# Attention pooling over 200 keys on eight cores: one opening transfer, biases ahead of octet 0's heads, octet 0's layer 2 ahead of octet 1's heads

## The chip, the cores and the metric

The kernel runs on the eight NeuronCores of one Trainium2 chip. Each core takes 256 of the 2048 batch rows, and the cores exchange nothing. The metric is the device time of one launch, in microseconds, of the slowest core.

## What is computed

For each batch row with a query of 64 numbers and 200 keys of 64 numbers, a small network gives each key a score; a softmax over the valid keys turns the scores into weights, and the output is the weighted sum of the keys with the query behind it.

```python
din_all = jnp.concatenate([q, keys, q - keys, q * keys], axis=-1)     # 256 wide
h = jax.nn.relu(jnp.einsum('btd,dh->bth', din_all, W1) + b1)          # 80 wide
h = jax.nn.relu(jnp.einsum('btd,dh->bth', h, W2) + b2)                # 40 wide
logits = jnp.einsum('btd,dh->bth', h, W3) + b3
mask = (jnp.arange(T)[None, :] < seq_len[:, None])[:, None, :]
scores = jnp.where(mask, jnp.transpose(logits, (0, 2, 1)), MASK_VAL)
scores = jax.nn.softmax(scores, axis=-1)
out = jnp.squeeze(jnp.matmul(scores, keys), axis=1)
return jnp.concatenate([out, query], axis=-1)
```

Everything is in float32.

## The kernel before

A core's 256 batch rows are cut into 32 octets of eight: four pairs of two rows, the two sides of a pair lying on partitions 0 to 63 and 64 to 127. Since the query of a row is fixed, the first layer is folded: its weights on the keys become `w_own = w_prod * query + (w_k - w_diff)` for each pair, and its weights on the query become a bias, `w_query` (`w_q + w_diff`) times the query. VectorE (DVE) makes `w_key` (L593), `w_query` (L601) and the own weights of octets 0 and 1 (L597); GpSimd (POOL) makes those of all later octets (L269, L274), up to six octets ahead.

The 80 hidden units are split into 64 ("heads") and 16 ("tails"). Per octet TensorE (PE) does

- `layer1_heads` (L345): eight matmuls into two banks of PSUM, `head_ps` (for octet 0 two banks of `pair_ps`);
- `layer1_tails` (L353): four matmuls into `tail_ps`;
- `layer2_heads` (L379) and `layer2_tails` (L387): eight and four matmuls that add up in `pair_ps`;
- `layer3` (L401): four matmuls into `out_ps`, for two octets (a group) together;
- `share_out` (L414), from step 5 on: softmax numerators of an earlier octet, spread over the partitions, with which VectorE pools the keys (L654).

ScalarE (ACT) and VectorE take the results out: ReLU of the heads, one side each (`heads`, L503 and L608), ReLU of the tails (`tails_out`, L511) and of layer 2 (`layer2_out`, L520 and L524) on ScalarE. There is one set of head banks, so the heads of octet g wait until both ReLUs of octet g - 1 are done:

```python
if g >= 2:
    pe.wait_ge(h1_act, g)
    pe.wait_ge(h1_dve, g)
```

The order on each engine is written out by hand. PE's loop does at each step the heads of octet `step`, layer 2 of octet `step - 1`, layer 3 of octet `step - 2` and the tails of octet `step`. ScalarE does at each step layer 2's output of octet `step - 2`, the tails' of `step - 1` and the heads' of `step`. The last three groups are pooled at the end by matmuls (`pool_part`, L449).

The biases are made once: `biases` (L325, L328) multiplies `w_query` by all queries, and ScalarE adds b1 (L559 `head_bias`, L561 `tail_bias`). No ReLU of octet 0 can start before that.

All loads stand on one queue, SyncE's (SP). Ahead of the loop are: `first` (into `w`: three parts of W1 and the queries of two octets), keys of octet 0, `second` (into `q`: the fourth part of W1, biases, all queries), keys of octet 1, `third` (into `w2`), keys of octet 2, `rest` (into `c`) and `lengths`; then the keys of later octets, six ahead of PE. While the first loads travel, PE runs three matmuls on zeros (`WARM_UPS`, L316).

Of the kernel before, what the change touches and what calls it, by code (L numbers as in the profile page):

```python
# [6 lines left out]
INT32 = mybir.dt.int32  # L7
# [3 lines left out]
CORES = 8  # L11
# [18 lines left out]
WARM_UPS = (512, 512, 256)  # L30
# [10 lines left out]
W1_AT, EARLY_AT = 0, 3 * WCOLS  # L41
FIRST = EARLY_AT + FIRST_OWN * PAIRS
W1_Q_AT, BIAS_AT = 0, WCOLS
QUERY_AT = BIAS_AT + 3
SECOND = QUERY_AT + OCTETS * PAIRS
W2_AT, W2T_AT = 0, H2_PAD
THIRD = W2T_AT + SIDES * H2_PAD
# [5 lines left out]
REST = TURN_AT + PAIRS * MOST * SIDES  # L53


def build(nc, keys_t, key_rows, first, second, third, rest, lengths, pooled_out, late_out, query_out):
    ctx = ExitStack()
    with ctx:
# [6 lines left out]
        def sem(name):  # L65
# [5 lines left out]
        q = sbuf("q", [128, SECOND])  # L71
        w2 = sbuf("w2", [128, THIRD])
        c = sbuf("c", [128, REST])
        idle = sbuf("idle", [128, 512])
# [10 lines left out]
        len_i = sbuf("len_i", [128, GROUPS], INT32)  # L85
# [17 lines left out]
        w1_k, w1_diff, w1_prod = (w[:, W1_AT + n * WCOLS:W1_AT + (n + 1) * WCOLS] for n in range(3))  # L103
        q_early = w[:, EARLY_AT:FIRST].rearrange("p (g n) -> p g n", g=FIRST_OWN)
        w1_q = q[:, W1_Q_AT:BIAS_AT]
        b1_head, b1_tail, b2_col = (q[:, BIAS_AT + n:BIAS_AT + n + 1] for n in range(3))
        q_all = q[:, QUERY_AT:SECOND].rearrange("p (g n) -> p g n", g=OCTETS)
        w2_head = w2[:, W2_AT:W2T_AT]
        w2_tail = w2[:, W2T_AT:THIRD]
# [5 lines left out]
        turn = c[:, TURN_AT:REST]  # L115
# [6 lines left out]
        first_in, second_in, third_in, rest_in, lengths_in = (  # L122
            sem(n) for n in ("first_in", "second_in", "third_in", "rest_in", "lengths_in"))
# [3 lines left out]
        w1_ready = sem("w1_ready")  # L127
        bias_done = sem("bias_done")
# [96 lines left out]
        def _(sp):  # L225
# [35 lines left out]
        def _(pool):  # L261
            pool.wait_ge(first_in, 16)
            pool.wait_ge(second_in, 16)
# [14 lines left out]
            def lengths_to_float():  # L278
                pool.wait_ge(lengths_in, 16)
                nc.gpsimd.tensor_copy(len_f[:], len_i[:]).then_inc(len_ready, 1)  # L280
# [16 lines left out]
            for g in range(FIRST_OWN, OCTETS):  # L297
                if g % 2 == 0:
                    wait(pool, pieces_ready, g // 2 - SHARE_LAG + 2)
                own_weights(g)  # L300
                if g == FIRST_OWN + 2:
                    nc.gpsimd.memset(turned[:], 0.0).then_inc(turned_zero, 1)
                if g == FIRST_OWN + 3:
                    lengths_to_float()
                    mask(0)
                    shares()
                    mask(1)
                if g > FIRST_OWN + 3 and g % 2 == 0:
                    mask(g // 2 - 1)
# [3 lines left out]
        def _(pe):  # L313
            pe.wait_ge(idle_ready, 1)
            for n, columns in enumerate(WARM_UPS):
                nc.tensor.matmul((out_ps, tail_ps)[n % 2][:, 0:columns], idle[:, 0:128], idle[:, 0:columns],  # L316
                                 start=True, stop=True)

            def biases():
                pe.wait_ge(w1_ready, 2)  # L320
                pe.wait_ge(second_in, 16)
# [38 lines left out]
            def layer2_heads(g):  # L360
# [3 lines left out]
                if g == 0:  # L364
                    pe.wait_ge(third_in, 16)
                    pe.wait_ge(bias_ready, 2)
# [16 lines left out]
            def layer2_tails(g):  # L383
                pe.wait_ge(tail_ready, g + 1)
                for p in range(PAIRS):
                    rows = slice(QUAD * p, QUAD * (p + 1))
                    last = nc.tensor.matmul(bank_of(p)[:, 0:T], w2_tail[rows], tails[rows, g % TAIL_SLOTS],  # L387
                                            start=False, stop=True, skip_group_check=True)
                last.then_inc(h2_done, 1)
# [64 lines left out]

            for step in range(OCTETS):
                layer1_heads(step)
                if step == 0:
                    biases()
                if step >= 1:
                    layer2_heads(step - 1)  # L460
                    layer2_tails(step - 1)
                if SHARE_LAG <= step < SHARE_LAG + SHARED:
                    share_out(step - SHARE_LAG)
                if step < LAST:
                    if step >= 2:
                        layer3(step - 2)
                    layer1_tails(step)
                else:
# [26 lines left out]
        def _(act):  # L495
# [61 lines left out]
            act.wait_ge(second_in, 16)  # L557
# [243 lines left out]
```

## Time and profile before

| what | us |
| --- | --- |
| median of three runs | 115.02 |
| the three runs | 112.1, 126.98, 115.02 |
| the profiled execution | 112.38 |
| its slowest core, first to last instruction | 110.5 |
| its other cores | 109.4 to 110.4 |
| TensorE busy on the slowest core | 104.7 |
| VectorE and ScalarE busy, each | 83.3 |
| GpSimd busy | 71.7 |

The profiled execution's 112.38 us hold the span of 110.5 us and 1.88 us around it. A profile of one execution has a row per instruction or run of instructions: when it began, how long it took, and what released it when the engine had been idle. A busy time is a share of the whole span; the opening, the long middle and the end have limits of their own, so each is read by itself.

### The profile page before, as it was taken

The page shows a single profiled execution, that of the slowest core. Times are in us where ns is not written, and L with a number is a line of the kernel's source. Part 1 is how long each engine was busy: PE and PEld are TensorE (multiplying, and loading weights), DVE is VectorE, ACT ScalarE, POOL GpSimd, SP SyncE. Part 2 cuts the span into 40 slices and gives each one's busy share as a digit, 9 for nine tenths or more (in the row PEclk, how much of TensorE's full clock was granted, in tenths as well). Part 3 has the DMA queues.
Part 4 walks back from the last instruction along what each step waited for, and adds up shares of the span by engine and source line. Part 5 has one row for each costly group of instructions (what it writes and reads, how often), then busy time and mean ns, then how long its engine had stood idle before and what let it go on. Part 6 is the DMA issues. An engine that isn't in the chain of part 4 may idle for free.

```text
span 110.5 us, 5187 instructions; the slowest of 8 cores (109.4 to 110.5 us)
## 1 busy us (share of the span) xinstructions
PE 104.7 (95%) x2046; PEld 66.5 (60%) x2046; DVE 83.3 (75%) x368; ACT 83.3 (75%) x229; POOL 71.7 (65%) x84
## 2 busy tenths in 40 slices
PE   4969997999999999999999999999999999999991
PEld 2336664666556666666666666666666665665860
DVE  1453225778998888998888898888888988877451
ACT  5036875979697979899797979797979889695451
POOL 0029999989896959595959778695959598000000
PEclk9999999999999999999999999999999999999999
DMA  3899997556444344445455444444443566640023
GB/s 83 205 277 260 310 322 226 149 148 159 120 125 139 122 125 141 140 147 150 155 148 154 151 153 137 115 126 117 142 141 133 142 196 208 205 177 10 0 71 97
DMA packets 6546, 16.93 MB, mean 153 GB/s; under 512 B 974, under 2 KB 2126, under 8 KB 6222
## 3 DMA queue, kind: packets, MB, share of 16 engines
q1 hardware_dynamic: 6522, 16.60, 50.8%
q8 instruction: 16, 0.26, 1.1%
q14 instruction: 8, 0.07, 0.2%
HBM read 16.09 MB, written 0.51 MB: 150 GB/s over the span
## 4 chain that ended last, share of the span: by engine, by line
PE 87%; DMA 6%; DVE 3%; issue 1%; SPq 1%
PE head_ps L345 23%; PE pair_ps L379 20%; PE pair_ps L387 15%; PE out_ps L401 13%; PE tail_ps L353 9%; DMA keys<-keys_t 6%; PE pair_ps L449 3%; PE pair_ps L414 2%; DVE product L654 1%; DVE pieces L637 1%; PE head_ps L428 1%; DVE rest_of L630 1%; SPq L231 0%; SPq L227 0%; PE tail_ps L441 0%
## 5 line engine op out<-in xcount | busy, mean ns | idle before, releaser
L654 DVE CUSTOM_DVE_ANT_0 product<-pair_ps,keys 128x200 f32<-128x200 f32 x104 | 31.8, 363 | 7.4 <-PE pair_ps L414 7.4
L269 POOL TENSOR_TENSOR w_scaled<-w,q 128x384 f32<-128x384 f32 x30 | 24.9, 830 | 19.1 <-DVE pieces L637 11.7
L274 POOL TENSOR_TENSOR w_own<-w_scaled,w_key 128x384 f32<-128x384 f32 x30 | 30.5, 1016 | 2.4
L520 ACT ACTIVATE h<-pair_ps,q 128x200 f32<-128x200 f32 x60 | 22.4, 424 | 11.6 <-PE pair_ps L387 11.6
L345 PE MATMUL head_ps<-keys,w_own 64*64 64x200 f32 x496 | 28.5, 342 | 1.6 <-DMA keys<-keys_t 0.9
L379 PE MATMUL pair_ps<-h,w 64*64 64x200 f32 x512 | 27.9, 330 | 0.1
L608 DVE TENSOR_SCALAR h<-head_ps,head_bias 128x200 f32<-128x200 f32 x62 | 23.4, 419 | 5.7 <-PE head_ps L345 5.6
L503 ACT ACTIVATE h<-head_ps,head_bias 128x200 f32<-128x200 f32 x62 | 23.2, 425 | 3.6 <-PE head_ps L345 1.6
L345 PEld LDWEIGHTS head_ps<-keys,w_own 64*64 64x64 f32 x496 | 16.0, 132 | 12.9 <-issue 10.1
L379 PEld LDWEIGHTS pair_ps<-h,w 64*64 64x64 f32 x512 | 19.5, 132 | 3.0 <-issue 0.7
L387 PE MATMUL pair_ps<-tails,w 32*128 32x200 f32 x256 | 20.0, 380 | 0.0
L524 ACT ACTIVATE h<-pair_ps,q 128x400 f32<-128x400 f32 x30 | 17.9, 595 | 0.1
L401 PE MATMUL out_ps<-h,c 128*32 128x200 f32 x256 | 17.5, 345 | 0.0
L353 PE MATMUL tail_ps<-keys,w_own 128*32 128x200 f32 x256 | 16.8, 334 | 0.0
L387 PEld LDWEIGHTS pair_ps<-tails,w 32*128 32x128 f32 x256 | 10.2, 183 | 9.1 <-issue 8.8
L292 POOL TENSOR_SCALAR penalty<-c,len_f 128x200 f32<-128x200 f32 x16 | 15.4, 965 | 0.1
L511 ACT ACTIVATE tails<-tail_ps,tail_bias 128x200 f32<-128x200 f32 x32 | 13.6, 424 | 0.0
L353 PEld LDWEIGHTS tail_ps<-keys,w_own 128*32 128x32 f32 x256 | 8.0, 110 | 2.8 <-issue 0.5
L401 PEld LDWEIGHTS out_ps<-h,c 128*32 128x32 f32 x256 | 5.2, 108 | 7.2 <-issue 6.9
L654 DVE DVE_READ_ACCUMULATOR2_ANT pooled<- 128x1 f32 x104 | 8.7, 83 | 0.0
L619 DVE SCALAR_TENSOR_TENSOR out_ps<-c,len_f,out_ps 128x200 f32<-128x200 f32 x16 | 6.8, 427 | 2.3 <-POOL penalty L292 1.9
L414 PE MATMUL pair_ps<-pieces,share_pieces 32*128 32x200 bf16 x104 | 6.9, 244 | 0.1
(57 smaller groups left out, 66.1 us busy)
## 6 DMA issues: line engine op xcount, KB each, us to landing
keys<-keys_t SPq DMA_DIRECT2D x32, 400.0 KB, 3.7
rows<-key_rows SPq DMA_DIRECT2D x3, 800.0 KB
late_out<-pooled_late SPq DMA_DIRECT2D x2, 128.0 KB, 2.0
w<-first SPq DMA_DIRECT2D x1, 148.0 KB, 2.4
c<-rest SPq DMA_DIRECT2D x1, 145.0 KB, 6.9
late_out<-pooled_late SPq DMA_DIRECT2D x2, 64.0 KB, 1.6
q<-second SPq DMA_DIRECT2D x1, 113.5 KB, 4.6
w<-third SPq DMA_DIRECT2D x1, 96.0 KB, 5.8
```

Source lines behind the costliest of these rows:

```text
L269: nc.gpsimd.tensor_tensor(w_scaled[:], w1_prod[:, None, :].broadcast_to(shape), q_all[:, g, :, None].broadcast_to(shape), ALU.mult).then_i ...
L274: nc.gpsimd.tensor_tensor(w_own[:, g % OWN_SLOTS], w_scaled[:], w_key[:, None, :].broadcast_to(shape), ALU.add).then_inc(own_step, 1)
L345: last = nc.tensor.matmul(head_banks(g)[HALF * r:HALF * (r + 1), s, T * col:T * (col + 1)], w_own[side, g % OWN_SLOTS, p, 0:HEAD], keys[si ...
L353: last = nc.tensor.matmul(tail_ps[QUAD * p:QUAD * (p + 1), 0:T], w_own[:, g % OWN_SLOTS, p, HEAD:WCOLS], keys[:, g, p], start=True, stop=True)
L379: nc.tensor.matmul(bank_of(2 * r + col)[HALF * s:HALF * (s + 1), 0:T], w2_head[half], h1[half, g % H1_SLOTS, s, col], start=True, stop=Tru ...
L387: last = nc.tensor.matmul(bank_of(p)[:, 0:T], w2_tail[rows], tails[rows, g % TAIL_SLOTS], start=False, stop=True, skip_group_check=True)
L401: last = nc.tensor.matmul(out_ps[QUAD * p:QUAD * (p + 1), 0:T], w3[:, o], h2[:, g % H2_SLOTS, p], start=o == 0, stop=o == MOST - 1)
L503: last = nc.scalar.activation(h1[:, g % H1_SLOTS, 0, col], head_banks(g)[:, 0, T * col:T * (col + 1)], ACT.Relu, bias=head_bias[:, 0, g, c ...
L520: nc.scalar.activation(h2[:, g % H2_SLOTS, p], bank_of(p)[:, 0:T], ACT.Relu, bias=b2_col).then_inc(h2_ready, 1)
L524: nc.scalar.activation(slot[:, :, 1], pair_ps[:, 2:4, 0:T], ACT.Relu, bias=b2_col).then_inc(h2_ready, 1)
L608: last = nc.vector.tensor_scalar(h1[:, g % H1_SLOTS, 1, col], head_banks(g)[:, 1, T * col:T * (col + 1)], head_bias[:, 1, g, col:col + 1], ...
L654: last = nc.vector.tensor_tensor_reduce(out=product[:, g % 2, p], in0=shared(p), in1=keys[:, g, p], scale=1.0, scalar=0.0, op0=ALU.mult, o ...
```

## The change

The four loads of constants at the opening become one, `first`, in front of all keys: four parts of W1, the biases, all queries, W2 and two columns that mark the sides. `lengths` moves into `rest`. `w2_tail` is now made from W2's tail rows by two ScalarE copies, scaled by the side columns. PE warms up with three matmuls of 256 columns, does the biases, one more warm-up, and then the loop, in which octet 0's layer 2 stands behind octet 0's tails, ahead of octet 1's heads. ScalarE takes octet 0's layer 2 out ahead of octet 1's heads. On GpSimd the first mask is made after octet 3's weights instead of octet 5's, and the memset of `turned` moves from octet 4 to octet 7.

```diff
-WARM_UPS = (512, 512, 256)
+WARM_UP, WARM_UPS = 256, 3
...
             sp.dma_start(w[:], first).then_inc(first_in, 16)
-            load_keys(0)
-            sp.dma_start(q[:], second).then_inc(second_in, 16)
-            load_keys(1)
-            sp.dma_start(w2[:], third).then_inc(third_in, 16)
-            load_keys(2)
+            for g in range(3):
+                load_keys(g)
             sp.dma_start(c[:], rest).then_inc(rest_in, 16)
-            sp.dma_start(len_i[:], lengths).then_inc(lengths_in, 16)
...
                 own_weights(g)
-                if g == FIRST_OWN + 2:
-                    nc.gpsimd.memset(turned[:], 0.0).then_inc(turned_zero, 1)
-                if g == FIRST_OWN + 3:
+                if g == FIRST_OWN + 1:
                     lengths_to_float()
                     mask(0)
+                if g == FIRST_OWN + 2:
                     shares()
+                if g == FIRST_OWN + 3:
                     mask(1)
+                if g == FIRST_OWN + 5:
+                    nc.gpsimd.memset(turned[:], 0.0).then_inc(turned_zero, 1)
...
-            for n, columns in enumerate(WARM_UPS):
-                nc.tensor.matmul((out_ps, tail_ps)[n % 2][:, 0:columns], idle[:, 0:128], idle[:, 0:columns],
-                                 start=True, stop=True)
+            def warm_up():
+                nc.tensor.matmul(tail_ps[:, 0:WARM_UP], idle[:, 0:128], idle[:], start=True, stop=True)
...
             def layer2_tails(g):
+                if g == 0:
+                    pe.wait_ge(w2_ready, SIDES)
                 pe.wait_ge(tail_ready, g + 1)
...
+            for _ in range(WARM_UPS):
+                warm_up()
+            biases()
+            warm_up()
+
             for step in range(OCTETS):
                 layer1_heads(step)
-                if step == 0:
-                    biases()
-                if step >= 1:
+                if step >= 2:
                     layer2_heads(step - 1)
                     layer2_tails(step - 1)
...
                     layer1_tails(step)
+                    if step == 0:
+                        layer2_heads(0)
+                        layer2_tails(0)
...
-            act.wait_ge(second_in, 16)
+            act.wait_ge(first_in, 16)
+            for s in range(SIDES):
+                nc.scalar.activation(w2_tail[:, s], w2t_in, ACT.Copy, scale=of_side[:, s:s + 1]).then_inc(w2_ready, 1)
             act.wait_ge(bias_done, 1)
...
             for step in range(OCTETS):
-                if step >= 2:
+                if step >= 3:
                     layer2_out(step - 2)
                 if step >= 1:
                     tails_out(step - 1)
+                if step == 1:
+                    layer2_out(0)
                 heads(step)
...
             nc.vector.tensor_tensor(w_key[:], w1_k, w1_diff, ALU.subtract).then_inc(w1_ready, 1)
+            nc.vector.tensor_tensor(w_query[:], w1_q, w1_diff, ALU.add).then_inc(w1_ready, 1)
             dve.wait_ge(w1_ready, 1)
             for g in range(FIRST_OWN):
                 for p in range(PAIRS):
-                    nc.vector.scalar_tensor_tensor(w_own[:, g, p], w1_prod, q_early[:, g, p:p + 1], w_key[:],
+                    nc.vector.scalar_tensor_tensor(w_own[:, g, p], w1_prod, q_all[:, g, p:p + 1], w_key[:],
                                                    ALU.mult, ALU.add).then_inc(first_own, 1)
-                if g == 0:
-                    dve.wait_ge(second_in, 16)
-                    nc.vector.tensor_tensor(w_query[:], w1_q, w1_diff, ALU.add).then_inc(w1_ready, 1)
```

TensorE, from octet 0's heads to octet 2's, before. `pair_ps<-keys` are octet 0's heads, `pair_ps<-q` and `out_ps<-q` the biases, `tail_ps` the tails, `pair_ps<-h` and `pair_ps<-tails` layer 2:

```order
L345 MATMUL pair_ps<-keys,w_own 64x200 x8
L325 MATMUL pair_ps<-q,w_query 64x64 x4
L328 MATMUL out_ps<-q,w_query 32x32 x4
L353 MATMUL tail_ps<-keys,w_own 32x200 x4
L345 MATMUL head_ps<-keys,w_own 64x200 x8
L379 MATMUL pair_ps<-h,w 64x200 x8
L387 MATMUL pair_ps<-tails,w 128x200 x4
L353 MATMUL tail_ps<-keys,w_own 32x200 x4
L345 MATMUL head_ps<-keys,w_own 64x200 x8
```

TensorE, the same stretch with the change:

```order
L310 MATMUL tail_ps<-idle 128x256 x3
L317 MATMUL pair_ps<-w,w_query 64x64 x4
L320 MATMUL out_ps<-w,w_query 32x32 x4
L310 MATMUL tail_ps<-idle 128x256
L337 MATMUL pair_ps<-keys,w_own 64x200 x8
L345 MATMUL tail_ps<-keys,w_own 32x200 x4
L370 MATMUL pair_ps<-h,w 64x200 x8
L380 MATMUL pair_ps<-tails,w_tail 128x200 x4
L337 MATMUL head_ps<-keys,w_own 64x200 x8
L345 MATMUL tail_ps<-keys,w_own 32x200 x4
L337 MATMUL head_ps<-keys,w_own 64x200 x8
```

The biases moved ahead of octet 0's heads, between warm-ups, and layer 2 of octet 0 moved ahead of octet 1's heads; behind octet 1's tails come octet 2's heads at once.

ScalarE, from the biases to octet 2's heads, before (`h<-head_ps` and the first `h<-pair_ps,head_bias` are ReLUs of heads, `h<-pair_ps,q` those of layer 2):

```order
L559 ACTIVATE head_bias<-pair_ps,q 128x128
L561 ACTIVATE tail_bias<-out_ps,q 128x32
L503 ACTIVATE h<-pair_ps,head_bias 128x200 x2
L511 ACTIVATE tails<-tail_ps,tail_bias 128x200
L503 ACTIVATE h<-head_ps,head_bias 128x200 x2
L520 ACTIVATE h<-pair_ps,q 128x200 x2
L524 ACTIVATE h<-pair_ps,q 128x2x200
L511 ACTIVATE tails<-tail_ps,tail_bias 128x200
L503 ACTIVATE h<-head_ps,head_bias 128x200 x2
```

ScalarE, the same stretch with the change:

```order
L558 ACTIVATE w_tail<-w 128x64 x2
L560 ACTIVATE head_bias<-pair_ps,w 128x128
L562 ACTIVATE tail_bias<-out_ps,w 128x32
L502 ACTIVATE h<-pair_ps,head_bias 128x200 x2
L510 ACTIVATE tails<-tail_ps,tail_bias 128x200
L519 ACTIVATE h<-pair_ps,w 128x200 x2
L523 ACTIVATE h<-pair_ps,w 128x2x200
L502 ACTIVATE h<-head_ps,head_bias 128x200 x2
L510 ACTIVATE tails<-tail_ps,tail_bias 128x200
L502 ACTIVATE h<-head_ps,head_bias 128x200 x2
```

Two copies came in ahead of the biases, and the three activations of octet 0's layer 2 moved from behind octet 1's heads to ahead of them.

## Rows read from the trace of the kernel before

**Rows 1.** The page: span, GB/s in 40 slices, chain by engine

```profile
span 110.5 us, 5187 instructions; the slowest of 8 cores (109.4 to 110.5 us)
...
GB/s 83 205 277 260 310 322 226 149 148 159 120 125 139 122 125 141 140 147 150 155 148 154 151 153 137 115 126 117 142 141 133 142 196 208 205 177 10 0 71 97
...
PE 87%; DMA 6%; DVE 3%; issue 1%; SPq 1%
```

**Rows 2.** One of the other cores: span, mean granted TensorE clock

```profile
core 6: 110.0 us, clock 1.000
```

**Rows 3.** Chain that ended last, core 0, in order of time: start, us, what

```profile
8.34 0.91 PE head_ps L345 x16
9.25 0.68 PE pair_ps L379 x16
...
17.36 0.74 issue
```

**Rows 4.** Core 0's instructions, 0 to 12 us: start, us, engine, line, operation

```profile
3.15 0.26 DVE L593 TENSOR_TENSOR w_key<-w 128x96 f32<-128x96 f32 x1 [1.74 <-DMA w<-first]
...
6.23 0.26 DVE L601 TENSOR_TENSOR w_query<-q,w 128x96 f32<-128x96 f32 x1 [1.78 <-DMA q<-second]
...
6.54 0.35 PE L325 MATMUL pair_ps<-q,w_query 64*64 64x64 f32 x8
...
7.25 0.37 ACT L559 ACTIVATE head_bias<-pair_ps,q 128x128 f32<-128x128 f32 x1 [5.02 <-PE out_ps L328]
...
9.31 0.75 ACT L503 ACTIVATE h<-head_ps,head_bias 128x200 f32<-128x200 f32 x2 [0.41 <-PE head_ps L345]
...
10.54 0.75 ACT L520 ACTIVATE h<-pair_ps,q 128x200 f32<-128x200 f32 x2 [0.49 <-PE pair_ps L387]
...
10.88 0.91 PE L345 MATMUL head_ps<-keys,w_own 64*64 64x200 f32 x16
...
11.66 0.45 ACT L511 ACTIVATE tails<-tail_ps,tail_bias 128x200 f32<-128x200 f32 x1
```

**Rows 5.** DMA issues: out<-in, queue, count, KB each, median us to landing

```profile
keys<-keys_t SPq DMA_DIRECT2D x32, 400.0 KB, 3.7
...
w<-first SPq DMA_DIRECT2D x1, 148.0 KB, 2.4
...
q<-second SPq DMA_DIRECT2D x1, 113.5 KB, 4.6
```

**Rows 6.** Core 6's chain from 8 us on

```profile
8.40 0.76 ACT h L503 x2
9.16 0.11 issue
9.27 0.91 PE pair_ps L379 x16
10.18 0.55 PE pair_ps L387 x8
```

**Rows 7.** Stretches of core 0: busy us of each engine, granted clock, DMA share, GB/s

```profile
1.46:3.33 1.87, 1.87 (x3) 0.84 (x4) 0.18 (x1) 0.76 (x2) 0.00 (x0) 1.00 0.78 203
```

**Rows 8.** TensorE on core 2 (first row) and core 5, 1 to 12 us

```profile
4.71 0.59 PE L316 MATMUL out_ps<-idle 128*128 128x256 f32 x2
...
5.03 1.06 PE L316 MATMUL out_ps<-idle 128*128 128x256 f32 x2
6.42 1.44 PE L345 MATMUL pair_ps<-keys,w_own 64*64 64x200 f32 x16 [0.34 <-DMA keys<-keys_t]
```

**Rows 9.** TensorE's octet 4 heads on core 0 (second part) and core 3

```profile
18.10 0.40 PE L345 MATMUL head_ps<-keys,w_own 64*64 64x200 f32 x4 [0.74 <-issue]
...
16.81 0.91 PE L345 MATMUL head_ps<-keys,w_own 64*64 64x200 f32 x16
```

**Rows 10.** VectorE on core 0, mask wait and the ReLU behind it

```profile
17.35 0.43 DVE L619 SCALAR_TENSOR_TENSOR out_ps<-c,len_f,out_ps 128x200 f32<-128x200 f32 x1 [1.85 <-POOL penalty L292]
...
18.73 0.76 DVE L608 TENSOR_SCALAR h<-head_ps,head_bias 128x200 f32<-128x200 f32 x2 [0.54 <-PE head_ps L345]
```

More of the change, by code:

```diff
@@ L52, with build @@
 TURN_AT = PIECE_AT + MOST * SIDES + 2
-REST = TURN_AT + PAIRS * MOST * SIDES
-def build(nc, keys_t, key_rows, first, second, third, rest, lengths, pooled_out, late_out, query_out):
+LENGTHS_AT = TURN_AT + PAIRS * MOST * SIDES
+REST = LENGTHS_AT + GROUPS
+def build(nc, keys_t, key_rows, first, rest, pooled_out, late_out, query_out):
     ctx = ExitStack()
@@ L70, in build @@
         w = sbuf("w", [128, FIRST])
-        q = sbuf("q", [128, SECOND])
-        w2 = sbuf("w2", [128, THIRD])
+        w2_tail = sbuf("w2_tail", [128, SIDES, H2_PAD])
         c = sbuf("c", [128, REST])
-        idle = sbuf("idle", [128, 512])
+        idle = sbuf("idle", [128, WARM_UP])
         no_use = sbuf("no_use", [128, 1])
@@ L101, in build @@
         pooled_late = sbuf("pooled_late", [128, LATE, MOST * SIDES * E])
[L103 to L109, printed above, removed]
+        w1_k, w1_diff, w1_prod, w1_q = (w[:, W1_AT + n * WCOLS:W1_AT + (n + 1) * WCOLS] for n in range(4))
+        b1_head, b1_tail, b2_col = (w[:, BIAS_AT + n:BIAS_AT + n + 1] for n in range(3))
+        q_all = w[:, QUERY_AT:W2_AT].rearrange("p (g n) -> p g n", g=OCTETS)
+        w2_head, w2t_in = w[:, W2_AT:W2T_AT], w[:, W2T_AT:SIDE_AT]
+        of_side = w[:, SIDE_AT:FIRST]
         w3 = c[:, W3_AT:IOTA_AT].rearrange("p (o j) -> p o j", o=MOST)
@@ L386, in layer2_tails @@
                     rows = slice(QUAD * p, QUAD * (p + 1))
-                    last = nc.tensor.matmul(bank_of(p)[:, 0:T], w2_tail[rows], tails[rows, g % TAIL_SLOTS],
+                    last = nc.tensor.matmul(bank_of(p)[:, 0:T], w2_tail[rows].rearrange("t s u -> t (s u)"), tails[rows, g % TAIL_SLOTS],
                                             start=False, stop=True, skip_group_check=True)
@@ L728 @@
     first = np.zeros((CORES, 128, FIRST), np.float32)
-    second = np.zeros((CORES, 128, SECOND), np.float32)
-    second[:, :, QUERY_AT:] = query.reshape(CORES, OCTETS * PAIRS, SIDES * E).transpose(0, 2, 1)
-    first[:, :, EARLY_AT:] = second[:, :, QUERY_AT:QUERY_AT + FIRST_OWN * PAIRS]
+    first[:, :, QUERY_AT:W2_AT] = query.reshape(CORES, OCTETS * PAIRS, SIDES * E).transpose(0, 2, 1)
     by_octet = length.reshape(CORES, OCTETS, PAIRS, SIDES)
-    lengths = np.zeros((CORES, 128, GROUPS), length.dtype)
+    lengths = np.zeros((CORES, 128, GROUPS), np.int32)
     for g in range(OCTETS):
@@ L741 @@
             0, 1, 6, 5, 3, 2, 4, 7)).reshape(CORES, LATE, PART, T // PART, PAIRS, MOST * SIDES * E)
-    third = np.zeros((128, THIRD), np.float32)
     rest = np.zeros((128, REST), np.float32)
@@ L757 @@
         for n in range(4):
-            to, at = (second, W1_Q_AT) if n == 3 else (first, W1_AT + n * WCOLS)
+            at = W1_AT + n * WCOLS
             part = W1[E * ((n + 1) % 4):E * ((n + 1) % 4 + 1)]
-            to[:, rows, at:at + HEAD] = part[:, :HEAD]
-            to[:, rows, at + HEAD + TAIL * s:at + HEAD + TAIL * (s + 1)] = part[:, HEAD:]
-        second[:, rows, BIAS_AT] = b1[:HEAD]
+            first[:, rows, at:at + HEAD] = part[:, :HEAD]
+            first[:, rows, at + HEAD + TAIL * s:at + HEAD + TAIL * (s + 1)] = part[:, HEAD:]
+        first[:, rows, BIAS_AT] = b1[:HEAD]
         units = slice(H2_PAD * s, H2_PAD * s + H2)
-        second[:, units, BIAS_AT + 2] = b2
-        second[:, H2_PAD * s + H2, BIAS_AT + 2] = 1
-        third[rows, W2_AT:W2_AT + H2] = W2[:HEAD]
+        first[:, units, BIAS_AT + 2] = b2
+        first[:, H2_PAD * s + H2, BIAS_AT + 2] = 1
+        first[:, rows, W2_AT:W2_AT + H2] = W2[:HEAD]
         for o in range(MOST):
@@ L773 @@
             rows = slice(QUAD * p + TAIL * s, QUAD * p + TAIL * (s + 1))
-            third[rows, W2T_AT + H2_PAD * s:W2T_AT + H2_PAD * s + H2] = W2[HEAD:]
-            second[:, rows, BIAS_AT + 1] = b1[HEAD:]
-    given = [{"keys_t": keys_t[n], "key_rows": key_rows[n], "first": first[n], "second": second[n], "third": third, "rest": rest, "lengths": lengths[n]} for n in range(CORES)]
+            first[:, rows, W2T_AT:W2T_AT + H2] = W2[HEAD:]
+            first[:, rows, SIDE_AT + s] = 1
+            first[:, rows, BIAS_AT + 1] = b1[HEAD:]
+    rest_of_core = np.stack([rest] * CORES)
+    rest_of_core[:, :, LENGTHS_AT:] = lengths.view(np.float32)
+    given = [{"keys_t": keys_t[n], "key_rows": key_rows[n], "first": first[n], "rest": rest_of_core[n]} for n in range(CORES)]
     nc = bacc.Bacc("TRN2", target_bir_lowering=False)
```

25 lines of the change are left out of this document (10 added, 15 removed).

## Prediction

> **What bounds the kernel now.** The page comes first: the slowest core spans 110.5 us, and TensorE (PE) holds 87% of the chain that ended last; 6% of it is transfers [rows 1]. The cores lie within 1.1 us of each other; core 6 comes up below with 110.0 [rows 2]. The profiled execution took 112.38 us, so 1.88 us lie around the slowest span; I add the same to every span below. Three runs gave a median of 115.02 us, with one at 112.1 and one at 126.98; the profiled execution is near the lowest, and all numbers here are made against it.
>
> Read next the chain in order of time [rows 3]. PE's uninterrupted work begins at 8.34 us with octet 1's heads, whose keys land then. From there on one block of matmuls follows another, each beginning where the last ends, with a pause of 0.74 us inside octet 4's heads and little else. The steps behind the opening are the same in both kernels. So the change is worth what it does to one moment, **the start of octet 2's heads**, now 10.88 us on core 0 [rows 4], plus what becomes of the pause. Everything in the diff that doesn't reach that moment is free or lost.
>
> **The transfer.** The first transfer grows from 148.0 KB to 645 columns x 128 rows x 4 bytes = 322.5 KB, 174.5 KB more, and octet 0's keys (400 KB) stand behind it. On core 0 the first transfer's reader starts at 3.15, the query's at 6.23 and octet 1's heads at 8.34 [rows 4]; between them lie 513.5 KB and 400 KB [rows 5], so the queue delivers 167 and then 190 KB per us. The new first transfer is then usable at 3.15 + 174.5/190 to 174.5/167 = 4.07 to 4.19 us, and octet 0's keys another 2.11 to 2.40 later, 6.2 to 6.6; I take 6.4. The lower end comes from the page's fastest slice, 322 GB/s [rows 1]: 0.55 us for the growth and 1.27 for the keys, which gives 3.15 + 0.55 + 1.27 = 5.0. The measured pair is nearer, as it lies in the same stretch; that slice begins at 13.8 us, with nothing but key transfers under way. Octet 1's keys have 1122.5 KB instead of 1061.5 ahead of and in them, some 0.3 us more (8.7), and they stop being what is late.
>
> The Trainium skill (DMA: Bandwidth & Descriptors, Specifications) gives a fabric ceiling of 435 GB/s, by which the 178.7 thousand bytes added would cost an estimated 0.41 us and not the 0.92 to 1.04 of the rows. By that octet 0's keys would be there at 3.56 + 2.11 to 2.40 = 5.7 to 6.0 and the time would come out some 0.5 us below my forecast; the trace, at 167 to 190 KB per us, doesn't reach that rate here.
>
> **Biases ahead of the heads.** The eight bias matmuls, now between octet 0's heads and tails, and ScalarE's two bias activations run while the keys travel. They follow the start of w_query by 0.31 us on core 0 (6.23 to 6.54) [rows 4]; with w_key at 4.1 and w_query right behind it, they start at about 4.6. ScalarE has their results 0.71 us later (7.25). With the 256 column warm-up behind them (0.59 to 1.06 [rows 8]), at full or half clock, PE is through between 5.6 and 6.4, ahead of the keys. ScalarE waited 5.02 us at that place [rows 4], so its two new copies for w2_tail (64 columns each; head_bias with 128 takes 0.37) are covered. Cost nothing; if the keys came at 5.0, they would cost up to 1.4 us. What it gives: octet 0's ReLUs no longer wait for head_bias and tail_bias, which ScalarE could not begin before 7.25.
>
> **Layer 2 of octet 0 ahead of octet 1's heads, and its output ahead of octet 1's ReLUs on ScalarE.** PE does the same blocks as before between octet 0's heads and octet 2's; only their start moves. But octet 2's heads wait for octet 1's ReLUs on both engines (one pair of banks), and on ScalarE those now stand behind layer2_out(0), which waits for layer 2 to end. Before, they stood ahead of it. Follow that chain from the arrival of octet 0's keys, with core 6's rows where layer 2 starts from an idle PE [rows 6]: heads 0.91; 0.06 to ScalarE's start (9.25 to 9.31); ReLUs 0.76; 0.11 to PE; layer 2's heads 0.91 and tails 0.55; 0.06 to ScalarE (10.48 to 10.54); layer2_out 1.12 (10.54 to the next activation at 11.66); octet 1's ReLUs 0.75; 0.06 to PE. Sum 5.29 us. Octet 2's heads start at 6.4 + 5.3 = 11.7, against 10.88: **+0.8 us**. PE's own blocks alone would need 4.6: 1.84 up to layer 2, the 2.54 that layer 2 and octet 1's heads and tails took before (8.34 to 10.88), and 0.23 because layer 2's heads take 0.91 from idle instead of 0.68. So ScalarE's order costs 0.7 of it. What is late next is ScalarE, not the keys. Ends: keys at 5.0 give 10.3 (-0.6), at 6.6 give 11.9 (+1.0). ScalarE has layer2_out(0) out of the way at step 2, but PE has no wait for ScalarE there that this could shorten: its blocks already follow one another [rows 3].
>
> **Clock.** The column of the granted clock reads 1.00 even in the first warm-up [rows 7], but the rows show two levels: the same 256 column warm-up takes 0.59 us on core 2 and 1.06 on core 5, and octet 0's heads 0.91 and, on core 5, 1.44 [rows 8]: 2.4 and 1.2 GHz. On six of the eight cores the third warm-up begins at 5.03, as on core 5: they had run at the lower level since 1.46. The changed kernel warms up with 3 x 256 columns, each half of a 512 column one (1.87 us with its start [rows 7]), from about 1.4 to 4.1, then stands idle until the biases at 4.6, later on cores whose first transfer lands later; and these are small. So on some cores octet 0 will start at the lower level. Ends: nothing; or heads, layer 2 heads and tails all at half, 0.91 + 0.68 + 0.55 = 2.14 us, by their durations [rows 3, 6]. I take what core 5 paid, 1.44 - 0.91 = **+0.5 us** on the core that ends last.
>
> **The pause.** On core 0 octet 4's heads stop for 0.74 us at 17.36 and resume at 18.10, with nothing in the profile that they wait for; on core 3 the same block runs through from 16.81 [rows 3, 9]. If the end of the pause is fixed in time, a later PE eats it: 0 to -0.74 us on core 0. But core 6, without a pause, spans 110.0 and would get nothing back, so at most 0.5 of it shows in the slowest core. I take **-0.4 us**.
>
> **The rest at nothing.** VectorE's wait of 1.85 us for the first mask goes, since masks are made two steps earlier; VectorE's next ReLU there waited for PE's heads after that anyway, by 0.54 us [rows 10]. The memset of `turned` moves to step 7 on GpSimd, whose weights are three steps ahead. Three fewer issues on SP's queue put octet 3's keys some 1.4 us earlier, and PE needs these only at step 3.
>
> **Sum:** 110.5 + 0.8 + 0.5 - 0.4 = 111.4; with 1.88, **113.3 us**.
>
> **Rivals.** First, faster: the transfer keeps up and the pause shrinks or goes for another reason. Keys at 5.5, midway between the lower end 5.0 and 6.0, give octet 2's heads at 10.8 (-0.1); with 0.5 of the pause gone and no loss of clock the span is 109.9, **111.8 us**. For it: 322 GB/s in a later slice, and heads of octet 0 that on core 0 came straight behind the third warm-up, so that their keys may have been there before. Against it: the slower rate between the landings before 8.34.
>
> Second, slower, one mechanism: **the clock**. If the gap in front of the biases keeps PE at 1.2 GHz until octet 0's layer 2 is through, the chain pays 2.14 instead of 0.5: 110.5 + 0.8 + 2.14 - 0.4 = 113.0, **114.9 us**. It decides from the moment at which the first transfer lands: the later that is, the longer PE stands idle between warm-ups and biases. That the slowest of eight cores counts speaks for it; that biases and a fourth warm-up come before the heads, and that the heads, tails and layer 2 follow with few gaps, speaks against a clock that stays low to the end of layer 2. The Trainium skill (TensorE: Matmul & The Clock Gate, What's actually happening) says that the throttled state is the default and activity releases it. By that rule the time would lean to this rival; the trace agrees as far as core 5 goes, which had idled 0.34 us before its 1.44 us heads.
>
> Third, next to nothing moves: octet 2's heads come later, the pause gives most of it back, and no core loses clock. 110.5 + 0.8 - 0.5 = 110.8, **112.7 us**.
>
> **How the numbers follow.** Forecast (chain later, some clock lost) 0.45, 112.9 to 113.9; third rival 0.2; faster rival 0.2; clock rival 0.15. Its own range is one microsecond; for 8 in 10 I reach down to 111.6, most of the faster rival, and up to 114.8, half of the clock rival, in which not every block need run at half. A 2% change, 2.25 us, is about what a measurement of this kernel can tell from none: faster would mean under 110.1, below every case except keys at 5.0 with the whole pause gone, 0.03; slower over 114.6, the upper half of the clock rival, 0.09; within 0.88.
>
> **What would show it.** Right: w_key near 4.1 and octet 0's heads near 6.4 on core 0; bias activations before them; layer 2's heads ahead of octet 1's; on ScalarE layer2_out(0) ending just before octet 1's ReLUs, and PE idle before octet 2's heads with ScalarE named as releaser, near 11.7; on some cores octet 0's heads above 1.2 us; a pause in octet 4's heads shorter than 0.74. Wrong: octet 0's heads at 5.6 or before, octet 2's heads no later than 10.9, or all octet 0's blocks at 0.91.

## The result and the profile after

| what | before | after |
| --- | --- | --- |
| median, runs side by side | 114.09 | 114.22 |
| those runs | 112.1, 126.98, 115.02, 113.15 | 113.64, 114.91, 114.73, 113.72 |
| ratio of undisturbed runs | 1 | 1.0158, 95% interval 1.0108 to 1.0208 |
| the profiled execution | 112.38 | 113.64 |
| its slowest core | 110.5 | 111.9 |

The changed kernel is slower by 1.6%, some 1.8 us, and the interval excludes no change. The medians hide this: some executions, such as the 126.98, are disturbed, so the ratios are of undisturbed ones alone, e14_before_ahead4 has none, and the profiled spans of e3_both, e8_biases_only, e14_before_ahead4 and e16_l2_back_ahead4_rows are not compared. The forecast was 113.3 us, +0.8%, with most of its chance on a difference too small to tell; the profiled execution took 113.64, inside the range, but it is the lowest of the four (their mean is 114.25), and the measurement tells half a percent, finer than the 2% that the text counted on.

Page of after, answering to [rows 1], and three of its cores, answering to [rows 2]:

```profile
span 111.9 us, 5187 instructions; the slowest of 8 cores (109.7 to 111.9 us)
...
PE 91%; DMA 3%; ACT 2%; issue 1%; DVE 1%; ACTq 0%
```

```profile
core 3: 111.9 us, clock 1.000
core 4: 109.7 us, clock 1.000
...
core 6: 110.8 us, clock 0.999
```

Transfers halved in the chain (6% to 3%), ScalarE came into it, and the spread of the cores doubled, 2.2 us instead of 1.1. Core 4 spans less than before's slowest, core 3 spans 1.4 us more. The chain in order of time on core 3 (start, us, what), answering to [rows 3]:

```profile
0.74 3.59 DMA w<-first
5.59 1.15 PE tail_ps L310 x2
6.78 1.65 PE pair_ps L337 x16
8.52 0.75 ACT h L502 x2
9.40 1.17 PE pair_ps L370 x16
11.18 0.74 ACT h L519 x2
13.30 0.91 PE head_ps L337 x16
...
19.14 0.84 PE head_ps L337 x16
```

The chain leads from the first transfer over the fourth warm-up, octet 0's heads, their ReLU, layer 2 and its output to octet 2's heads at 13.30; before, these began at 10.62 to 11.65 on its cores. Octet 4's heads (19.14) run through, and no core of after pauses there.

TensorE on core 3, then on core 4 (start, us, engine, line, operation, [idle before <-releaser]), answering to [rows 4, 8 and 9]:

```profile
1.19 2.93 PE L310 MATMUL tail_ps<-idle 128*128 128x256 f32 x6 [1.19 <-DVE idle L594]
4.83 0.49 PE L317 MATMUL pair_ps<-w,w_query 64*64 64x64 f32 x8 [0.72 <-DVE w_query L597]
...
5.52 1.22 PE L310 MATMUL tail_ps<-idle 128*128 128x256 f32 x2
6.78 1.61 PE L337 MATMUL pair_ps<-keys,w_own 64*64 64x200 f32 x16
...
13.30 0.91 PE L337 MATMUL head_ps<-keys,w_own 64*64 64x200 f32 x16 [0.87 <-ACT h L502]
```

```profile
4.27 0.49 PE L317 MATMUL pair_ps<-w,w_query 64*64 64x64 f32 x8 [0.15 <-DVE w_query L597]
...
4.92 0.70 PE L310 MATMUL tail_ps<-idle 128*128 128x256 f32 x2
5.93 0.91 PE L337 MATMUL pair_ps<-keys,w_own 64*64 64x200 f32 x16 [0.31 <-DVE w_own L601]
...
11.56 0.91 PE L337 MATMUL head_ps<-keys,w_own 64*64 64x200 f32 x16 [0.95 <-ACT h L502]
```

The same 16 matmul records (each of the eight matmuls leaves two) take 1.61 us on core 3 and 0.91 on core 4, the fourth warm-up 1.22 and 0.70. Those are TensorE's two levels, 1.2 and 2.4 GHz, though the granted clock of both cores reads 1.000. Octet 0's heads took 1.61 on six cores (0, 1, 2, 3, 5, 7) and 0.91 on cores 4 and 6. From them to octet 2's heads it is 5.63 and 5.57 us on cores 4 and 6, and 6.27 to 6.98 on the six. On every core PE idles 0.87 to 0.95 us before octet 2's heads.

ScalarE on core 4, answering to [rows 6], is where that idle time is from:

```profile
9.37 0.75 ACT L519 ACTIVATE h<-pair_ps,w 128x200 f32<-128x200 f32 x2 [1.34 <-PE pair_ps L380]
10.00 0.60 ACT L523 ACTIVATE h<-pair_ps,w 128x400 f32<-128x400 f32 x1
10.48 0.75 ACT L502 ACTIVATE h<-head_ps,head_bias 128x200 f32<-128x200 f32 x2
```

Octet 1's ReLU begins as layer 2's output ends, 10.48; it ends at 11.23 and PE resumes at 11.56, 0.33 later.

The transfers of after, answering to [rows 5], and VectorE's first mask step on core 3, answering to [rows 10]:

```profile
keys<-keys_t SPq DMA_DIRECT2D x32, 400.0 KB, 3.5
...
w<-first SPq DMA_DIRECT2D x1, 322.5 KB, 3.6
```

```profile
18.93 0.43 DVE L620 SCALAR_TENSOR_TENSOR out_ps<-c,len_f,out_ps 128x200 f32<-128x200 f32 x1 [1.00 <-issue]
```

The wait of 1.85 us for the mask is gone, and the time did not get shorter with it.

Over all eight cores, octet 2's heads began at 10.62 to 11.65 (mean 11.04) and now at 11.56 to 13.45 (mean 12.83), +1.79. From there to the end it took 98.9 us in the mean and now 98.3, -0.6.

### The profile page after: what moved, and what is told of

Same layout as the page of the kernel before. It is cut to its first block, busy times and chain, and to the rows that moved or that the text cites. A ratio compares the mean times of both kernels' runs of the same rounds, so it can differ in the third digit from the quotient of the medians.

```text
span 111.9 us, 5187 instructions; the slowest of 8 cores (109.7 to 111.9 us)
## 1 busy us (share of the span) xinstructions
PE 106.3 (95%) x2048; PEld 68.0 (61%) x2048; DVE 82.0 (73%) x368; ACT 83.7 (75%) x231; POOL 71.5 (64%) x84
## 4 chain that ended last, share of the span: by engine, by line
PE 91%; DMA 3%; ACT 2%; issue 1%; DVE 1%; ACTq 0%
PE head_ps L337 23%; PE pair_ps L370 21%; PE pair_ps L380 16%; PE out_ps L394 14%; PE tail_ps L345 9%; DMA w<-first 3%; PE pair_ps L442 3%; PE pair_ps L407 2%; PE pair_ps L337 1%; ACT h L502 1%; PE tail_ps L310 1%; PE head_ps L421 1%; ACT h L519 1%; PE pair_ps L317 0%; ACT h L523 0%
## 5 line engine op out<-in xcount | busy, mean ns | idle before, releaser
L260 POOL TENSOR_TENSOR w_scaled<-w 128x384 f32<-128x384 f32 x30 | 24.9, 829 | 20.3 <-DVE pieces L638 13.8
L519 ACT ACTIVATE h<-pair_ps,w 128x200 f32<-128x200 f32 x60 | 22.4, 424 | 13.0 <-PE pair_ps L380 13.0
L380 PE MATMUL pair_ps<-tails,w_tail 32*128 32x200 f32 x256 | 20.0, 380 | 0.0
L523 ACT ACTIVATE h<-pair_ps,w 128x400 f32<-128x400 f32 x30 | 17.8, 594 | 0.0
L380 PEld LDWEIGHTS pair_ps<-tails,w_tail 32*128 32x128 f32 x256 | 10.2, 183 | 9.1 <-issue 9.1
```

Of the source, the lines that this page charges most:

```text
L260: nc.gpsimd.tensor_tensor(w_scaled[:], w1_prod[:, None, :].broadcast_to(shape), q_all[:, g, :, None].broadcast_to(shape), ALU.mult).then_i ...
L380: last = nc.tensor.matmul(bank_of(p)[:, 0:T], w2_tail[rows].rearrange("t s u -> t (s u)"), tails[rows, g % TAIL_SLOTS], start=False, stop= ...
L519: nc.scalar.activation(h2[:, g % H2_SLOTS, p], bank_of(p)[:, 0:T], ACT.Relu, bias=b2_col).then_inc(h2_ready, 1)
L523: nc.scalar.activation(slot[:, :, 1], pair_ps[:, 2:4, 0:T], ACT.Relu, bias=b2_col).then_inc(h2_ready, 1)
```

## The experiments

Three questions were open: what the 1.6% is made of (clock, or ScalarE's order), where the pause went, and whether a version without the loss is faster. Ratios are against the kernel before on the same chip, whose own median differed from chip to chip (112.96 to 115.0 us), so kernels are compared by their ratios. Before's lowest time differed as well (111.74, 112.03, 113.53 and 114.15 us on four chips), so a comparison of two ratios from different chips is less sure than their intervals say.

**More warm-up.** Only the number of warm-ups ahead of the biases is raised, to four and then to five.

```diff
-WARM_UP, WARM_UPS = 256, 3
+WARM_UP, WARM_UPS = 256, 4
```

> The changed kernel with four instead of three 256 column warm-ups ahead of the biases. Theory (clock): what makes octet 0 slow on six of eight cores (heads 1.61 us instead of 0.91, layer 2's heads up to 1.61) is the idle time of 0.15 to 1.17 us between the third warm-up and the biases; with it filled, octet 0's heads take 0.91 on most cores, octet 2's heads start 0.7 to 1.4 us earlier on those, and the ratio to the kernel before falls from 1.016 to about 1.007. Rival (the biases are small work that does not raise the clock, or the whole stretch is too short): heads stay at 1.61 on about six cores and the ratio stays at 1.016.

> The changed kernel with five 256 column warm-ups ahead of the biases instead of three (four left two or three of sixteen cores with slow heads of octet 0, three left fourteen of sixteen). Theory (the idle time before the biases keeps the clock low): octet 0's heads take 0.91 us on all or all but one core, octet 2's heads start 5.6 us after octet 0's, 11.8 to 12.5, ratio about 1.004 to 1.008. Rival (chance of the moment, not the gap): two or more cores stay at 1.61 and the ratio at 1.012.

Four gave 1.0121 (1.0055 to 1.0187). Six cores ran octet 0's heads in 0.91; cores 5 and 7 took 1.61 and spanned 111.8 and 111.9 us, where the others spanned 109.9 to 111.3. TensorE on core 5 of that kernel:

```profile
5.58 1.22 PE L310 MATMUL tail_ps<-idle 128*128 128x256 f32 x2
6.82 1.61 PE L337 MATMUL pair_ps<-keys,w_own 64*64 64x200 f32 x16
```

Five gave 1.0036 (0.9980 to 1.0092), no difference from before. All eight cores ran at the upper level; TensorE on core 4, its slowest:

```profile
6.95 0.91 PE L337 MATMUL pair_ps<-keys,w_own 64*64 64x200 f32 x16 [0.44 <-DMA keys<-keys_t]
...
12.51 0.91 PE L337 MATMUL head_ps<-keys,w_own 64*64 64x200 f32 x16 [0.88 <-ACT h L502]
```

So two matmuls on zeros take back 1.2 points of the 1.6, with each ratio known to about half a point. The slowest of eight cores counts, which is likely why curing all but two (e1) wins little. The Trainium skill (TensorE: Matmul & The Clock Gate, What's actually happening) says that throttled is the default and activity releases it; the traces agree, 1.61 us falling to 0.91 as warm-up is added.

**The same from the other side.** The kernel before with a shorter warm-up, nothing else:

```diff
-WARM_UPS = (512, 512, 256)
+WARM_UPS = (256, 256, 256)
```

> The kernel before with three warm-ups of 256 columns and nothing else changed. Theory (the shorter warm-up and the idle time behind it keep the clock low): octet 0's heads take 1.61 us on most cores here too; since octet 1's keys come later anyway, only what stays low beyond 8.3 us counts, octet 2's heads 0 to 1.5 us later, ratio 1.003 to 1.012. Rival (the clock is lost to the biases ahead of the heads, not to the warm-up): heads 0.91 on most cores, ratio 1.00.

It gave 1.0085 (1.0043 to 1.0127). TensorE on core 0:

```profile
6.79 1.61 PE L345 MATMUL pair_ps<-keys,w_own 64*64 64x200 f32 x16 [2.41 <-DMA keys<-keys_t]
...
9.48 1.61 PE L345 MATMUL head_ps<-keys,w_own 64*64 64x200 f32 x16
10.87 1.56 PE L379 MATMUL pair_ps<-h,w 64*64 64x200 f32 x16
```

The kernel before loses its clock too once the warm-up ends 2.4 us ahead of the heads, without biases or layer 2 being moved; six of its eight cores ran octet 0's heads in 1.61 or 1.62.

**ScalarE's order.** After, with layer 2's output of octet 0 put back behind octet 1's ReLUs; alone (e2), with four warm-ups (e3) and with five (e11).

```diff
-                if step >= 3:
+                if step >= 2:
                     layer2_out(step - 2)
...
-                if step == 1:
-                    layer2_out(0)
                 heads(step)
```

> The changed kernel with ScalarE's order of before: layer2_out(0) behind octet 1's ReLUs. Theory (ScalarE's order): PE's wait of 0.87 us ahead of octet 2's heads goes, octet 2's heads start about 0.9 us earlier after the start of octet 0's heads (4.7 instead of 5.6 at full clock), and the ratio falls from 1.016 to about 1.008. Rival (the wait only moves): octet 1's layer 2 then waits as long for layer 2's output of octet 0, octet 3's heads start where they did, ratio 1.016.

> The changed kernel with both edits, the fourth warm-up and ScalarE's order of before. Theory (two separate losses on one chain): they add up, octet 2's heads start 1.6 us or more earlier on the slow cores, ratio 0.999 to 1.002. Rival (one of them is covered by the other or by the transfer): the ratio is that of the better single edit, about 1.007.

> The changed kernel with five warm-ups and only ScalarE's order of before. Theory (most of the wait ahead of octet 2's heads is the ReLUs' own time, which PE's order exposes): octet 2's heads 5.3 us after octet 0's instead of 5.6, PE still waits 0.59 us, for a ReLU; ratio 0.002 to 0.003 below the kernel with five warm-ups alone. Rival (ScalarE's order is the whole wait, as predicted): 4.7 us, no wait, 0.008 below.

e2 gave 1.0213 (1.0145 to 1.0282), with all eight cores at 1.61; e3 1.0098 (1.0050 to 1.0146); e11 0.9983 (0.9932 to 1.0034), within its noise of before. TensorE on core 3 of e2:

```profile
6.83 1.61 PE L337 MATMUL pair_ps<-keys,w_own 64*64 64x200 f32 x16
...
12.81 0.91 PE L337 MATMUL head_ps<-keys,w_own 64*64 64x200 f32 x16 [0.59 <-DVE h L607]
```

The idle time ahead of octet 2's heads fell from 0.87 to 0.59 in all three kernels (0.66 on some cores), not to nothing, and the chain at full clock from 5.6 to 5.28. So ScalarE's order costs 0.28 us on this chain; in time e3 and e1, on the same chip, differ by 0.2 points, less than their intervals can tell. The other 0.59 belongs to PE's order: with layer 2 moved ahead, only octet 1's tails (0.55) stand between octet 1's heads and octet 2's, and the ReLUs on both engines take longer. Before, layer 2 of octet 0 stood in that gap.

e2 also shows what the clock cost on one core. On its slowest core, 7, everything from octet 0's heads to octet 1's tails ran at the lower level, and octet 2's heads came 7.82 us behind octet 0's instead of 5.28, a loss of 2.5 us. Its octet 1 heads:

```profile
12.06 1.61 PE L337 MATMUL head_ps<-keys,w_own 64*64 64x200 f32 x16
```

**Parts of the change on the kernel before.** e4 takes GpSimd's order of masks alone; e8 the biases ahead of the heads, with `second` ahead of octet 0's keys and `w_query` made ahead of the own weights; e9 is e8 with octet 0's layer 2 and its output moved as in after, and `third` ahead of octet 1's keys.

```diff
-            load_keys(0)
             sp.dma_start(q[:], second).then_inc(second_in, 16)
+            load_keys(0)
...
+            biases()
             for step in range(OCTETS):
                 layer1_heads(step)
-                if step == 0:
-                    biases()
```

> The kernel before with only the changed order on GpSimd: first mask after octet 3's weights, second after octet 5's, memset of turned after octet 7's. Theory (the order on GpSimd gave what the changed kernel regained behind octet 2's heads, 0.66 us in the mean): the pause in octet 4's heads and the waits for VectorE near 28 to 32 us go, ratio about 0.994. Rival (the pause comes from the opening's transfers and belongs to the order of loads): the pause stays, 0.3 to 0.7 us on about six cores, ratio 1.00.

> The kernel before with the second transfer put directly behind the first, ahead of octet 0's keys, and the biases ahead of octet 0's heads; layer 2, warm-ups, masks as before. Theory (octet 1's keys decide where PE's uninterrupted work begins, and the biases were covered): octet 1's heads still start at 8.2 to 8.6, octet 2's at 10.8 to 11.2, ratio 1.00 (0.996 to 1.004). Rival (the biases were what octet 2's heads waited for): octet 2's heads come 0.3 us or more earlier, ratio 0.997 or less.

> As the kernel with the biases ahead, and octet 0's layer 2 and its output moved ahead of octet 1's heads and their ReLUs as in the change (the third transfer is put ahead of octet 1's keys, since it is needed sooner). Theory (the move exposes octet 1's ReLUs and ScalarE's output between octet 1's and octet 2's heads): octet 2's heads start 5.6 us after octet 0's, near 11.8, PE waits 0.87 us there for ScalarE, ratio 1.006 to 1.010 against 1.00 without the move. Rival (the move is harmless, only clock and transfer cost): ratio as without the move.

e4: 1.0012 (0.9983 to 1.0040), and the pause stayed, so the masks are worth nothing that can be told and were not its cause. e8: 1.0132 (1.0027 to 1.0237); two cores ran the first heads in 1.61. e9: 1.0157 (1.0047 to 1.0266), the loss of after, with two cores in 1.61, one in 1.13, and idle 0.87 before octet 2's heads. So the clock is lost on some cores even with the long warm-up and with the biases at 6.02, straight behind it. That the biases' move does it is not shown: e17 below has the opening of before, biases behind octet 0's heads, and four of its cores took 1.19 to 1.56 for those heads, where before had one (1.44) and e4 none. TensorE on core 3 of e17:

```profile
6.02 1.56 PE L345 MATMUL pair_ps<-keys,w_own 64*64 64x200 f32 x16
```

In e8 octet 0's keys also stand behind `second`, and its heads began at 6.61 to 7.77 instead of 5.57 to 6.43; which of the two costs the 1.3% is open, and so is what tips one core and not another.

**Biases without layer 2's move.** After with five warm-ups and layer 2 of octet 0 back in its place on PE and ScalarE (e10); the same with W2 in a transfer of its own behind octet 1's keys (e12).

```diff
-                if step >= 2:
+                if step >= 1:
                     layer2_heads(step - 1)
...
-                    if step == 0:
-                        layer2_heads(0)
-                        layer2_tails(0)
```

> The changed kernel with five warm-ups ahead of the biases and octet 0's layer 2 back behind octet 1's heads, on PE and on ScalarE; one transfer, biases ahead and masks stay. Theory (layer 2 was the cover for octet 1's ReLUs): PE waits for nothing ahead of octet 2's heads; octet 1's heads start with their keys at 8.5 to 9.0, octet 2's 2.54 us later at 11.0 to 11.6, about 1 us ahead of the kernel with five warm-ups alone; ratio 0.994 to 0.998. Rival (octet 1's keys, later by the bigger first transfer, take the place of the wait): octet 1's heads at 9.5 to 10, octet 2's at 12.0 to 12.5, ratio 1.002 to 1.006.

> As the kernel with five warm-ups and layer 2 back, with W2 and the side columns (65 KB) in a transfer of their own behind octet 1's keys, and the two w2_tail copies ahead of octet 0's tails on ScalarE. Theory (bytes ahead of octet 1's keys set octet 1's heads): the keys land 0.3 us earlier, octet 2's heads 0.2 to 0.4 us earlier, ratio 0.002 to 0.003 lower. Rival (65 KB more or less are lost in the spread of landings): no difference.

e10: 1.0025 (0.9988 to 1.0063), e12: 1.0015 (0.9974 to 1.0055); the size of the first transfer is not felt. Octet 2's heads began at 11.12 in the mean, 1.7 us earlier than in after and with a wait on one core only, and yet nothing was won: PE paused in octet 4's heads, and again near the end. Core 7 of e10:

```profile
11.54 0.91 PE L337 MATMUL head_ps<-keys,w_own 64*64 64x200 f32 x16
...
17.30 0.55 PE L337 MATMUL head_ps<-keys,w_own 64*64 64x200 f32 x3
19.20 0.73 PE L337 MATMUL head_ps<-keys,w_own 64*64 64x200 f32 x11 [1.35 <-issue]
...
102.71 0.57 PE L370 MATMUL pair_ps<-h,w 64*64 64x200 f32 x8 [1.23 <-issue]
```

An early PE pays the time back here. This is the pause of [rows 9], and it is the next question.

**The pause.** First, PE is made late: before with six 512 column warm-ups in place of two. Then the queues are lightened: keys four octets ahead instead of six, in the kernel before (e14) and in e10 (e15). Last, the three 800 KB transfers of rows for the end, which otherwise follow all keys, are issued behind the keys of octets 14, 19 and 24, with e15 (e16) and with the kernel before (e17).

```diff
-KEYS_AHEAD = 6
+KEYS_AHEAD = 4
```

> The kernel before with seven warm-ups (six of 512 columns), so that PE reaches octet 0 some 2 us later and everything else is as before. Theory (the pause in octet 4's heads ends at a fixed time near 17.6 to 18.1, and a later PE gets past it): no pause on any core, and from octet 2's heads to the end 98.0 to 98.6 us on every core instead of 98.4 to 99.6, as in the changed kernel. Rival (the pause goes with the order of loads): pauses of 0.3 to 0.7 us stay on most cores, 2 us later.

> The kernel before with keys loaded four octets ahead of PE instead of six, nothing else. Theory (PE's pauses with no named releaser come while the transfer queues are full, and an early PE runs into them): the queues are less full near 15 to 18 us, octet 4's heads run through on every core, and the time from octet 2's heads to the end falls from 98.9 to about 98.4 us in the mean; ratio 0.993 to 0.998. Rival (the pauses come from the place in PE's program, whatever the transfers do): pauses of 0.3 us and more stay on four cores or more, ratio 1.00.

> The changed kernel with five warm-ups, layer 2 back behind octet 1's heads, and keys four octets ahead instead of six. Theory (pause): octet 2's heads at 11.1 in the mean as with six ahead, but no pause in octet 4's heads; ratio 0.992 to 0.998 instead of 1.0025. Rival: the pauses stay, up to 2 us, ratio 1.002.

> As the one before, and the three row transfers of 800 KB, which stood together near the end, issued behind the keys of octets 14, 19 and 24. Theory (pauses near 93 and 100 us come with those transfers): no pause above 0.2 us after 90 us on any core, ratio another 0.003 lower on a chip that shows them. Rival: the late pauses stay.

> The kernel before with only the three row transfers issued earlier, behind the keys of octets 14, 19 and 24. Theory: pauses after 90 us go, those in octet 4's heads stay; ratio 0.995 to 1.000. Rival (the transfers then disturb the middle): new pauses near 45 to 75 us, ratio 1.000 or more.

e7 (one run, 117.35 us): octet 2's heads at 13.4 to 14.9, no pause in octet 4's heads on any core; but seven cores paused 0.40 to 1.16 us near the end, and from octet 2's heads on it took 98.28 to 100.64 us, not the 98.0 to 98.6 expected. e14: no pause there on any core, and yet no gain. Its four executions took 112.95 to 116.35 us (median 115.16), those of before on the same chip 113.53 to 118.0 (median 115.0); in the profiled one three cores paused 1.12 to 1.29 us near the end, and two ran octet 0's heads in 1.61. e15: **0.9855** (0.9764 to 0.9945), no pause there on any core, octet 2's heads at 11.2 in the mean. It still pauses 0.33 to 1.34 us near the end on four cores. e16: **0.9845** (0.9764 to 0.9926), without pauses at either place, though two cores pause 0.50 and 0.70 us at 50 us; beside e15 it is no gain that these intervals can tell. e17: 0.9905 (0.9797 to 1.0014), unclear; octet 4's heads lost time on six cores, and the pauses near the end were gone. TensorE on core 4 of e15, octet 4's heads:

```profile
18.40 0.91 PE L337 MATMUL head_ps<-keys,w_own 64*64 64x200 f32 x16
```

What PE waits for can be looked for in the queue of instructions. In the profile page's part on queues (packets, MB, share of 16 engines) q8 carries 16 packets, 0.26 MB, 16 KB each. One falls in 15.6 to 15.8 us on core 0 of before and one in 16.8 to 17.0 on core 7 of e10:

```profile
q8 instruction: 1, 0.02, 30.4%
```

```profile
q8 instruction: 1, 0.02, 28.1%
```

The packets begin at 15.67 and 16.96, and PE resumed at 18.10 and 19.20, 2.4 and 2.2 us behind. The same reading on all cores of all 18 kernels, 144 traces, with the loss taken as the distance from octet 4's heads to octet 5's over the usual 2.88 us:

| packet ahead of octet 4's heads by | core traces | that lost time | loss, us |
| --- | --- | --- | --- |
| 0.34 to 2.09 us | 29 | 28 | 0.20 to 2.20, once none |
| 2.11 to 2.36 us | 7 | 5 | 0.15 to 0.81, twice none |
| 2.52 us and more | 108 | 0 | none |

And the place is fixed by count: the break comes after the 9th of octet 4's 16 matmul records in the kernels with three large warm-ups (6 records), after the 3rd in those with five plus one (12 records). So the reading is that PE reaches a border in its program, and goes on 2.2 us or more after that block's packet was on its way. In before that packet came late on the six cores that lost time (14.82 to 15.94; 13.25 and 13.76 on the other two), with key transfers keeping the DMA engines busy for 96% of 11 to 15 us or more on all eight; with keys four ahead it came at 11.3 to 15.1. The Trainium skill (Runtime: NRT & Kernel Launch, Terms) says that an engine's instruction memory is refilled in blocks of 16 KiB; the packets of 16 KB agree. The late pauses have the same look: on core 7 of e10 a packet at 99.8 and PE again at 102.71, 2.9 us later. No run moved such a packet alone, so the queue as the cause of its lateness is argued from e14 to e16, which all lightened it, and not shown.

## Why the prediction was right and wrong

**Where the time is decided.** Right: the change is worth what it does to octet 2's heads, and to the pause. In the mean of the cores the first is +1.79, and the time behind it fell by 0.6, of which the pause in octet 4's heads is 0.5.

**The transfer.** Right: w_key at 3.49 to 4.80 (forecast 4.1), octet 0's heads at 5.93 to 7.12, mean 6.53 (forecast 6.4). The first transfer came at the rate of the rows, not of the ceiling. Only cores 1 and 6 waited for keys at octet 0's heads, though (6.62 and 6.84); on five others the fourth warm-up was what ended last, so that the 6.4 came out is in part luck.

**Biases ahead of the heads, at nothing.** Half right. They ran at 4.05 to 5.28, on time. But with PE at half clock the fourth warm-up ended at 6.74 on core 3, and on cores 0, 2, 3, 5 and 7 octet 0's heads follow it with no wait for keys: the cover that was named was used up there.

**Layer 2's move, +0.8.** The mechanism was right, PE idle before octet 2's heads with ScalarE named, and the chain is 5.6 us at full clock where 5.29 was forecast. Most of the missing 0.3 is the last handover: 0.06 us was put there, core 4 shows 0.33. The split failed: ScalarE's order costs 0.28, not 0.7. The sum of PE's blocks, 4.6, left out that octet 1's ReLUs take longer than the tails that hide them, whatever ScalarE does (0.59).

**Clock, +0.5. This is the step that failed.** The text took what core 5 had paid, one block of heads at half, for the core that ends last. Measured over 5.6, the six cores paid 0.67 to 1.38 us: heads (0.91 to 1.61), tails (0.55 to 0.89 on core 3), part of layer 2's heads (up to 1.61). On the slowest core it was 0.92, and in time the two further warm-ups of e6 took back 1.2 points, some 1.4 us. With five warm-ups the change costs 0.4%, no difference that can be told, and with three 1.6%, one that is clear; the forecast's 0.8% was of the first kind. In this trace the truth lies between the forecast (0.5) and the clock rival (2.14); core 7 of e2, with 2.5, shows that the rival's size can occur. That rival's deciding point was wrong: cores 1 and 2 had their biases at 4.05 and 4.17, without idle time, and ran slow; core 6 idled 0.49 us and ran fast. More warm-up cured most cores (e1) and then all (e6), whatever the landing of the first transfer.

**The pause, -0.4.** Right in size: six cores of before lost 0.38 to 1.11 us at octet 4, mean over all eight 0.50, and after lost none. The reason was left open; the packets of instructions point to it, as argued above.

**The rest at nothing.** Right as far as it was run: the order of masks and memset alone gave 1.0012 (e4).

In sum, for core 3: 12.2 forecast for octet 2's heads, plus 0.4 because its keys and warm-up were through later than 6.4, 0.3 chain, 0.4 clock, is its 13.30; and its rest is 98.6, 0.6 below what the forecast left for it (99.2). That 113.3 came within 0.3 us of the profiled 113.64 is therefore partly luck: three terms that were too small, 1.1 us together, met a rest that was 0.6 too large, and the profiled execution is the lowest of the four.

## What to carry to other kernels

When a matmul's warm-up is cut or moved, count which cores still run at the upper level, by the duration of one known block on each core, since the slowest core pays and the granted clock's column need not show it. Before moving a block ahead of another, ask what it was hiding: layer 2 stood in the gap that octet 1's ReLUs need. And when PE stops with nothing that it waits for, look at the instruction queue's packets. Loading less far ahead took the pause in octet 4's heads away in three kernels of three; it shortened the time only together with the changed opening (e15), not in the kernel before (e14).

## What the runs showed of the hardware

The granted clock reads 1.000 over stretches in which the same block takes 1.61 instead of 0.91 us. With three 256 column warm-ups ahead of the biases, 14 of 16 cores were slow at octet 0 (after, e2), with four 3 of 16 (e1, e3), with five none of 48 (e6, e10, e11, e12, e15, e16). PE lost up to 2.20 us in octet 4's heads in 28 of the 29 traces in which the 16 KB packet of that block came less than 2.1 us ahead of the heads, and in none of the 108 in which it came 2.5 us ahead or more.

Of the kernels here, e15 (0.9855) and e16 are faster than the kernel before on their chip by 1.5%. The same kernel with keys six octets ahead (e10) gave 1.0025, but on another chip, and after itself was not run beside e15. e15's lowest time, 112.55 us, is not below before's lowest on two other chips (111.74 and 112.03), so that it is the faster kernel everywhere is not shown.
